# Fewer and larger gathers of an expert's weights, and four steps moved, in a two-layer attention and expert kernel

## The chip, the cores and the metric

One Trainium2 chip, all 8 NeuronCores. Cores 0 to 3 lie on one die, 4 to 7 on the other. Every core runs the same program on its own half of one sequence (four sequences of 4096 tokens, 2048 tokens per core); the cores exchange nothing. The metric is the device time of the slowest core in microseconds, median of several runs.

## The reference, cut to what matters

```python
# x: (4, 4096, 1024); 16 heads, 16 query/key features per head, 64 values per head
q, k, v = x @ Wq.T, x @ Wk.T, x @ Wv.T
qf, kf = feature_map(q), feature_map(k)      # layernorm over 16, all products of two: 256 features
# causal linear attention with z = q . cumsum(k):  o / (z + 1e-10)
x1 = layernorm(x + o @ Wo.T)
# expert of a sequence, from its last token:
sel = argmax(softmax(gelu(x1[:, -1] @ Wp1 + bp1) @ Wp2 + bp2))
h = gelu(x1 @ W1[sel] + b1[sel])             # 1024 -> 2048
out = (h @ W2[sel] + b2[sel]) @ Wo2 + bo     # 2048 -> 1024 -> 1024
y = layernorm(x1 + 0.3 * out)
```

W1 holds 8 experts of 1024x2048, W2 8 experts of 2048x1024, in float32. Which expert a sequence takes is known only once its last token has been through the attention layer, so the kernel fetches the weights by an index that it computes.

## The kernel before, in words

A core's 2048 tokens are 16 blocks of 128 (NO = 16). Every engine has its own program, written out by hand; semaphores are the only order between them, and each engine takes its instructions in the order written.

Stage 1 (to about 205 us) projects the other half's and the own blocks and sums the linear-attention state. Stage 2, the attention stage (about 205 to 387 us on core 3), is a loop over the 16 blocks. In step i, TensorE (PE) computes the output of block i (`output`, L501 to L512), transposes keys and queries of block i+2 (`kq`, L462 to L465), computes the scores of block i+1 (L482), the output projection of block i-1 (`wo`, L530), and transposes (`oT` L520, `qfT` L472). ScalarE (ACT) copies each result out of PSUM: `kq` at L753, `qfT` at L759, the squared scores at L769, `oT` at L775, and applies the first layernorm of block i-3 (`norm1`, L787), which writes x1 into `vx` and counts up the semaphore `x1`. VectorE (DVE) divides by z (L1059 to L1063), adds the residual (`residual`, L1073, from the buffer `xr`), takes the statistics (L1079 to L1084), turns them into scale and shift (`rstd1`, L1089 and L1091) and builds the query features (L980). GpSimd (POOL) masks the scores in four pieces per block (`masks`, L246, two pieces per call) and copies even and odd heads (`even_odd`, L239).

Three buffers `xr` hold the float32 rows for the residual. SyncE (SP) loads block i's rows (L346) once x1 of block i-3 is written. The router (`router`) works beside steps 0 to 3; its last part on DVE (L1129 to L1133) writes the row numbers `idx` and counts up the semaphore `idx`.

After that POOL fetches the expert's weights, cast from float32 to bf16 on the way, by indirect DMAs ("gathers", DMA_INDIRECT): each takes one row per partition, 128 rows, whose numbers are a column of `idx`. W1 is laid out with 8 rows of 2048 values per partition and comes by 8 gathers (L250, two in each of i = 4 to 7), W2 with 16 rows of 1024 values and comes by 16 (L256, three in each of i = 9 to 12, two in i = 13 and 14). They stand behind the masks and `even_odd` of the step. The biases come by two gathers in i = 4. The target of W1 is the memory of the projection weights; that of W2 is `pre`, which the outputs of the blocks free one after another, hence the wait in `load_w2`.

Stage 3, the expert stage, takes the tokens in four groups of 512 (sc = 0 to 3). Per group PE computes 16 hidden tiles (`hidden`, L649, 8 matmuls each), 8 tiles of the second product (L674, 16 matmuls each) and four blocks of the last (L686); ACT applies GELU (L856), adds the bias (L865) and the last layernorm (L878); DVE adds x1+bias, made ahead by POOL (L306, semaphore `xb`), to the last product (L1189) and takes its statistics. Four PSUM banks (`gb`) go round between PE and ACT. x1 enters transposed: SP issues one DMA transpose per block (L327, `transposes`), for group 0 at i == 8 of its stage-2 loop, all four in a row. PE computes hidden(0, 0) and hidden(0, 1) ahead of the output projection of the last block, `wo(15)`; GELU 0 waits for it, since it writes over Wo. Behind the fourth GELU ACT has the two last first-layer norms.

## Time and profile before

| | |
|---|---|
| timed runs | 685.47, 686.19, 687.53 us (median 686.19) |
| profiled execution: span of the slowest core (core 3) | 684.7 us |
| spans of cores 0 to 7 | 680.8, 680.8, 676.5, 684.7, 675.1, 668.3, 672.0, 665.1 us |
| mean granted TensorE clock of the cores | 0.962 to 0.972 |
| busy on core 3 | PE 613.8 us (90%), DVE 337.9 (49%), ACT 305.3 (45%), POOL 147.2 (21%) |
| chain that ended last | PE 69%, DVE 8%, ACT 8%, issue 4%, DMA 4% |

A span runs from a core's first to its last instruction; what lies around it is the difference to the timed runs, 1.5 us against their median. Durations below are of this one execution. In a timeline a line is: start in us from the span's start, duration in us, engine, source line, operation, output <- inputs with their shapes, how many such instructions were merged, and in brackets the idle time of the engine before them and what ended it. "remote" stands for a releaser that the trace doesn't name. Matmuls are pipelined; their ends are modelled.

### The profile page before, as it was taken

The page shows a single profiled execution, that of the slowest core. Times are in us where ns is not written, and L with a number is a line of the kernel's source. Part 1 is how long each engine was busy: PE and PEld are TensorE (multiplying, and loading weights), DVE is VectorE, ACT ScalarE, POOL GpSimd, SP SyncE. Part 2 cuts the span into 40 slices and gives each one's busy share as a digit, 9 for nine tenths or more (in the row PEclk, how much of TensorE's full clock was granted, in tenths as well). Part 3 has the DMA queues.
Part 4 walks back from the last instruction along what each step waited for, and adds up shares of the span by engine and source line. Part 5 has one row for each costly group of instructions (what it writes and reads, how often), then busy time and mean ns, then how long its engine had stood idle before and what let it go on. Part 6 is the DMA issues. An engine that isn't in the chain of part 4 may idle for free.

```text
span 684.7 us, 12577 instructions; the slowest of 8 cores (665.1 to 684.7 us)
## 1 busy us (share of the span) xinstructions
PE 613.8 (90%) x4283; PEld 313.3 (46%) x4283; DVE 337.9 (49%) x774; ACT 305.3 (45%) x474; POOL 147.2 (21%) x203
## 2 busy tenths in 40 slices
PE   0699999999996996888788889999999999999995
PEld 0355555445554563445444434444444444444442
DVE  5186887788898476576665740016001600160006
ACT  0233333655556565676566365115323542253224
POOL 4000110222123222644545700004000500050000
PEclk9999999999997698999999989999999999999998
DMA  8963493332003001599576730302030304030003
GB/s 142 150 116 58 62 157 46 47 47 40 9 3 123 1 3 35 122 184 151 145 127 126 130 98 1 62 0 94 1 61 1 123 1 62 1 123 1 1 0 154
DMA packets 33293, 48.03 MB, mean 70 GB/s; under 512 B 19648, under 2 KB 19664, under 8 KB 32848
## 3 DMA queue, kind: packets, MB, share of 16 engines
q0 software_dynamic: 9136, 23.09, 21.7%
q1 hardware_dynamic: 24096, 24.15, 13.1%
q8 instruction: 36, 0.59, 0.3%
q14 instruction: 25, 0.20, 0.1%
HBM read 57.71 MB, written 8.39 MB: 97 GB/s over the span
## 4 chain that ended last, share of the span: by engine, by line
PE 69%; DVE 8%; ACT 8%; issue 4%; DMA 4%; DVEq 3%; SPq 2%; another core or an unknown queue 2%; ACTq 0%
PE p L674 16%; PE p L649 14%; PE p L414 13%; PE p L686 7%; PE p L378 5%; PE p L530 3%; DMA cf<-bp 3%; ACT qfT L759 3%; PE p L429 2%; PE p L512 2%; ACT att L769 2%; DVE st L1091 1%; SPq L327 1%; PE p L482 1%
## 5 line engine op out<-in xcount | busy, mean ns | idle before, releaser
L1189 DVE SCALAR_TENSOR_TENSOR xr<-p,feat 128x1024 f32<-128x1024 f32 x8 | 9.8, 1225 | 212.3 <-PE p L686 212.3
L649 PE MATMUL p<-x1T,wproj 128*128 128x512 bf16 x512 | 111.8, 379 | 0.8 <-ACT wo_h L856 0.8
L674 PE MATMUL p<-wo_h,pre 128*128 128x512 bf16 x512 | 111.2, 379 | 0.0
L414 PE MATMUL p<-wproj 128*128 128x512 bf16 x480 | 108.5, 379 | 0.0
L649 PEld LDWEIGHTS p<-x1T,wproj 128*128 128x128 bf16 x512 | 49.8, 98 | 62.0 <-issue 2.5
L674 PEld LDWEIGHTS p<-wo_h,pre 128*128 128x128 bf16 x512 | 50.1, 98 | 60.4
L414 PEld LDWEIGHTS p<-wproj 128*128 128x128 bf16 x480 | 47.0, 98 | 53.7
L707 ACT CAST vx<-p 128x512 bf16<-128x512 f32 x64 | 37.4, 589 | 68.1 <-PE p L414 65.8
L246 POOL TENSOR_SCALAR_AFFINE_SELECT att<-att 128x512 bf16<-128x512 bf16 x64 | 43.2, 695 | 92.9 <-ACT att L769 92.6
L856 ACT ACTIVATE wo_h<-p,cf 128x512 bf16<-128x512 f32 x64 | 42.5, 687 | 43.5 <-PE p L649 43.5
L865 ACT ACTIVATE xn<-p,cf 128x512 bf16<-128x512 f32 x32 | 22.0, 687 | 88.5 <-PE p L674 88.5
L980 DVE TENSOR_TENSOR feat<-xn 128x2048 bf16<-128x2048 bf16 x47 | 60.5, 1286 | 0.5 <-issue 0.5
L306 POOL TENSOR_TENSOR feat<-vx,wproj 128x1024 f32<-128x1024 bf16 x8 | 17.2, 2163 | 183.8 <-DVE st L1207 183.8
L686 PE MATMUL p<-xn 128*128 128x512 bf16 x256 | 55.9, 379 | 0.0
L378 PE MATMUL p<-wproj 128*128 128x256 bf16 (+1 forms) x256 | 47.8, 331 | 2.0 <-DVE att L948 2.0
L530 PE MATMUL p<-wo_h,xn 128*128 128x512 bf16 x128 | 35.3, 427 | 4.8 <-ACT xn L775 4.8
L686 PEld LDWEIGHTS p<-xn 128*128 128x128 bf16 x256 | 25.1, 98 | 30.2
L769 ACT ACTIVATE att<-p 128x512 bf16<-128x512 f32 x64 | 35.6, 612 | 6.1 <-PE p L482 3.2
L753 ACT COPY kq<-p 128x896 bf16<-128x896 bf16 x16 | 14.5, 906 | 46.7 <-remote 24.4
L759 ACT COPY qfT<-p 128x1024 bf16<-128x1024 bf16 x32 | 33.0, 1030 | 4.7 <-PE p L472 4.7
L878 ACT ACTIVATE qfT<-xr,st 128x1024 f32<-128x1024 f32 (+1 forms) x16 | 19.4, 1214 | 29.7 <-DVE st L1174 29.7
L378 PEld LDWEIGHTS p<-wproj 128*128 128x128 bf16 x256 | 23.0, 99 | 19.6 <-issue 3.2
(187 smaller groups left out, 800.5 us busy)
## 6 DMA issues: line engine op xcount, KB each, us to landing
xr<-xres SPq DMA_DIRECT2D x16, 512.0 KB
out<-qfT SPq DMA_DIRECT2D x15, 512.0 KB, 2.7
wproj<-xo POOLq DMA_DIRECT2D x16, 256.0 KB, 6.4
wproj<-xw POOLq DMA_DIRECT2D x16, 256.0 KB, 3.8
wproj<-wv POOLq DMA_DIRECT2D x4, 512.0 KB, 17.6
wo_h<-wo POOLq DMA_DIRECT2D x1, 2048.0 KB, 19.4
xn<-wo POOLq DMA_DIRECT2D x2, 1024.0 KB, 13.6
pre<-wk SPq DMA_DIRECT2D x4, 256.0 KB, 4.9
```

The lines of the kernel that those rows point to most:

```text
L246: eng.affine_select(a4, a4, pattern=[[0, 4], [1, 128]], compare_op=ALU.is_ge, fill=0.0, base=0, channel_multiplier=-1).then_inc(s["mask"], 1)
L378: ins = eng.matmul(qkb[n % 2][:, c0:512], x[:, 128 * k:128 * (k + 1)], wqk3[:, k, c0:512], start=(k == 0), stop=(k == 7))
L414: ins = eng.matmul(vb[n % 3], x[:, 128 * k:128 * (k + 1)], wv3[:, k, 512 * w:512 * (w + 1)], start=(k == 0), stop=(k == 7))
L530: ins = eng.matmul(pp[n % 2][:, 512 * w:512 * (w + 1)], OT[i % 2][:, 128 * k:128 * (k + 1)], WO[:, 1024 * k + 512 * w:1024 * k + 512 * (w ...
L649: ins = eng.matmul(g, W1E[:, 2048 * k + 128 * ft:2048 * k + 128 * (ft + 1)], x1t3[:, k, :], start=(k == 0), stop=(k == 7))
L674: ins = eng.matmul(g, W2E[:, 1024 * f + 128 * dt:1024 * f + 128 * (dt + 1)], HSB[:, 512 * f:512 * (f + 1)], start=(f == 0), stop=(f == 15))
L686: ins = eng.matmul(pp[n % 2][:, 512 * w:512 * (w + 1)], RT[:, 512 * k + 128 * tc:512 * k + 128 * (tc + 1)], WO2[:, 1024 * k + 512 * w:1024 ...
L707: eng.copy(v3[:, 8 * w:8 * (w + 1), 0:64], vb[n % 3].rearrange("p (h c) -> p h c", c=64)).then_inc(s["v"], 1)
L759: eng.copy(QFT[:, 2048 * (i % 2) + 1024 * half:2048 * (i % 2) + 1024 * (half + 1)], t).then_inc(s["t"], 1)
L769: eng.activation(att[i % 2][:, 512 * u:512 * (u + 1)], sb[n % 2], AF.Square, scale=0.25).then_inc(s["s"], 1)
L856: eng.activation(HSB[:, 512 * ft:512 * (ft + 1)], g, AF.Gelu, bias=CF[:, C_B1 + ft:C_B1 + ft + 1]).then_inc(s["g"], 1)
L980: return eng.tensor_tensor(dst.rearrange("p (h d i) -> p h d i", d=8, i=16), window(x, 0, [[24, 16], [0, 8], [1, 16]]), window(x, 0, [[24, ...
```

## The change

The weights' tables get rows four times as long, so that one gather brings four of the former rows of each partition: W1 comes by two gathers of 128 rows of 32 KB, W2 by four of 16 KB (bytes in float32; half of that in bf16 at the target). The index columns and their factors follow. On POOL a gather now stands between the two mask calls of a step: W1 in i = 4 and 6, b1 and b2 in i = 5 and 7, W2 in i = 8, 10 and 12, and its last one behind the loop. The x1+bias sums begin only when all 16 x1 are written. SP issues the transposes of group 0 one by one in i = 6 to 9, each behind that step's load of `xr`. On ACT the last two first-layer norms stand behind all 16 GELUs of group 0. Counts that PE waits for follow the new numbers of gathers.

```diff
-        ("W1", [E * 1024, F]), ("W2", [E * F, D]), ("b1", [E * 128, 16]), ("b2", [E * 128, 8]),
+        ("W1", [E * 256, 4 * F]), ("W2", [E * 512, 4 * D]), ("b1", [E * 128, 16]), ("b2", [E * 128, 8]),
...
             def load_w1(k):
-                eng.indirect_dma_start(W1E[:, 2048 * k:2048 * (k + 1)], None, d["W1"],
+                eng.indirect_dma_start(W1E[:, 8192 * k:8192 * (k + 1)], None, d["W1"],
                                        bass.IndirectOffsetOnAxis(ap=idx[:, k:k + 1], axis=0)).then_inc(s["w1"], 16)
             def load_w2(f):
-                eng.wait_ge(s["p_ps"], p_o((2048 * (f + 1) - 1) // 2600, 1) + 1)
-                eng.indirect_dma_start(W2E[:, 1024 * f:1024 * (f + 1)], None, d["W2"],
+                eng.wait_ge(s["p_ps"], p_o((8192 * (f + 1) - 1) // 2600, 1) + 1)
+                eng.indirect_dma_start(W2E[:, 4096 * f:4096 * (f + 1)], None, d["W2"],
                                        bass.IndirectOffsetOnAxis(ap=idx[:, 8 + f:9 + f], axis=0)).then_inc(s["w2"], 16)
...
-            for i in range(NO):
-                if i + 1 < NO:
-                    masks(i + 1, 0)
-                    masks(i + 1, 2)
+            def gathers(i):
+                if i == 4:
+                    eng.wait_ge(s["idx"], 1)
+                if i in (4, 6):
+                    load_w1((i - 4) // 2)
+                elif i in (8, 10, 12):
+                    load_w2((i - 8) // 2)
+                if i in (5, 7):
+                    nm, off, n = (("b1", C_B1, 16), ("b2", C_B2, 8))[(i - 5) // 2]
+                    eng.indirect_dma_start(CF[:, off:off + n], None, d[nm],
+                                           bass.IndirectOffsetOnAxis(ap=idx[:, 24:25], axis=0)).then_inc(s["bias"], 16)
+            for i in range(NO - 1):
+                masks(i + 1, 0)
+                gathers(i)
+                masks(i + 1, 2)
                 if i + 3 < NO:
                     even_odd(i + 3)
-                if i == 4:
-                    eng.wait_ge(s["idx"], 1)
...
-                if 4 <= i < 8:
-                    load_w1(2 * i - 8)
-                    load_w1(2 * i - 7)
-                if i in (9, 10, 11, 12):
-                    for f in range(3 * (i - 9), 3 * (i - 9) + 3):
-                        load_w2(f)
...
+            eng.wait_ge(s["p_ps"], p_o(NO - 1, 1) + 1)
+            load_w2(3)
+            eng.dma_start(WO2[:, 0:4096], d["wo2"][:, 0:4096]).then_inc(s["wo2_0"], 16)
+            eng.dma_start(WO2[:, 4096:8192], d["wo2"][:, 4096:8192]).then_inc(s["wo2_1"], 16)
             eng.wait_ge(s["bo"], 1)
             eng.wait_ge(s["t_ps"], T_AT["qfT", 2 * NO - 1] + 1)
+            eng.wait_ge(s["x1"], NO)
             for i in range(NO):
-                eng.wait_ge(s["x1"], i + 1)
...
-                if i == 8:
+                eng.dma_start(xr[i % 3], d["xres"][128 * i:128 * (i + 1), :]).then_inc(s["xr%d" % (i % 3)], 16)
+                if 6 <= i < 10:
                     eng.wait_ge(s["t_ps"], T_AT["rt", 1] + 1)
-                    transposes(0)
-                eng.dma_start(xr[i % 3], d["xres"][128 * i:128 * (i + 1), :]).then_inc(s["xr%d" % (i % 3)], 16)
+                    transposes(0, i - 6, i - 5)
...
-                    if sc == 0 and ft == 3:
-                        std1(NO - 2)
-                        std1(NO - 1)
-                        norm1(NO - 2)
-                        norm1(NO - 1)
+                if sc == 0:
+                    std1(NO - 2)
+                    std1(NO - 1)
+                    norm1(NO - 2)
+                    norm1(NO - 1)
```

## Rows read from the trace of the kernel before

**Rows 1.** Timeline of ACT, core 3, line L753: start and duration in us.
```profile
269.36 0.91 ACT L753 COPY kq<-p 128x896 bf16<-128x896 bf16 x1 [6.11 <-PE p L465]
...
312.85 0.91 ACT L753 COPY kq<-p 128x896 bf16<-128x896 bf16 x1 [3.48 <-remote]
321.43 0.91 ACT L753 COPY kq<-p 128x896 bf16<-128x896 bf16 x1 [1.68 <-PE p L465]
...
365.39 0.91 ACT L753 COPY kq<-p 128x896 bf16<-128x896 bf16 x1 [3.48 <-remote]
```

**Rows 2.** Timeline of ACT, core 7, line L753.
```profile
266.64 0.91 ACT L753 COPY kq<-p 128x896 bf16<-128x896 bf16 x1 [6.14 <-PE p L465]
...
310.26 0.91 ACT L753 COPY kq<-p 128x896 bf16<-128x896 bf16 x1 [1.68 <-PE p L465]
321.69 0.91 ACT L753 COPY kq<-p 128x896 bf16<-128x896 bf16 x1 [4.54 <-PE p L465]
...
347.96 0.91 ACT L753 COPY kq<-p 128x896 bf16<-128x896 bf16 x1 [1.70 <-PE p L465]
```

**Rows 3.** Timeline of PE, core 3, lines L649 and L674 (first expert matmuls).
```profile
387.84 3.62 PE L649 MATMUL p<-x1T,wproj 128*128 128x512 bf16 x16
...
402.23 10.52 PE L649 MATMUL p<-x1T,wproj 128*128 128x512 bf16 x48
413.34 13.97 PE L649 MATMUL p<-x1T,wproj 128*128 128x512 bf16 x64 [0.59 <-ACT wo_h L856]
427.15 27.79 PE L674 MATMUL p<-wo_h,pre 128*128 128x512 bf16 x128
```

**Rows 4.** Timeline of PE, core 7, first L649.
```profile
367.97 3.62 PE L649 MATMUL p<-x1T,wproj 128*128 128x512 bf16 x16
```

**Rows 5.** Timeline of all engines, core 3, one attention step with gathers.
```profile
288.96 0.97 POOL L250 DMA_INDIRECT wproj<-W,idx  x1 [0.15 <-issue]
...
289.87 0.22 PE L465 MATMUL p<-ident,feat 128*128 128x128 bf16 x1
...
292.06 0.91 ACT L753 COPY kq<-p 128x896 bf16<-128x896 bf16 x1 [3.50 <-remote]
```

**Rows 6.** Timeline of all engines, core 7, the same place of another step.
```profile
338.08 0.97 POOL L256 DMA_INDIRECT pre<-W,idx  x1 [0.16 <-issue]
...
338.99 0.22 PE L465 MATMUL p<-ident,feat 128*128 128x128 bf16 x1
...
339.35 0.91 ACT L753 COPY kq<-p 128x896 bf16<-128x896 bf16 x1 [1.68 <-PE p L465]
```

**Rows 7.** Timeline of all engines, core 3, seam to the expert stage.
```profile
385.35 4.33 POOL L306 TENSOR_TENSOR feat<-vx,wproj 128x1024 f32<-128x1024 bf16 x2
...
385.92 7.95 DVE L1091 SCALAR_TENSOR_TENSOR st<-st 128x1 f32<-128x1 f32 x1
...
396.25 6.14 PE L530 MATMUL p<-wo_h,xn 128*128 128x512 bf16 x16 [4.79 <-ACT xn L775]
```

**Rows 8.** Timeline of DVE, core 7, the residual add that waited for its rows.
```profile
317.98 1.22 DVE L1073 TENSOR_TENSOR xr<-xr,p 128x1024 f32<-128x1024 f32 x1 [2.85 <-DMA xr<-xres]
```

**Rows 9.** Timeline of all engines, core 7: norm1, mask pair, add of one step.
```profile
341.12 1.25 ACT L787 ACTIVATE vx<-xr,st 128x1024 bf16<-128x1024 f32 x1
...
341.50 1.55 POOL L246 TENSOR_SCALAR_AFFINE_SELECT att<-att 128x512 bf16<-128x512 bf16 x2
...
344.94 1.22 DVE L1073 TENSOR_TENSOR xr<-xr,p 128x1024 f32<-128x1024 f32 x1 [0.68 <-PE p L530]
```

**Rows 10.** DMA views (packets, MB, share): core 3, 85:96; core 7, 284:287; core 5.
```profile
q0 software_dynamic: 97, 1.59, 93.6%
...
q0 software_dynamic: 74, 0.29, 66.1%
q1 hardware_dynamic: 78, 0.28, 31.6%
...
xr<-xres SPq DMA_DIRECT2D x16, 512.0 KB, 4.6
```

More of the change, by code:

```diff
@@ L199, in _ @@
             eng.iota(io[:, 0:16], pattern=[[-32, 4], [-8, 4]], base=0, channel_multiplier=1)
-            eng.iota(io[:, 16:24], pattern=[[1, 8]], base=0, channel_multiplier=8)
-            eng.iota(io[:, 24:40], pattern=[[1, 16]], base=0, channel_multiplier=16)
+            eng.iota(io[:, 16:24], pattern=[[1, 8]], base=0, channel_multiplier=2)
+            eng.iota(io[:, 24:40], pattern=[[1, 16]], base=0, channel_multiplier=4)
             eng.iota(io[:, 40:48], pattern=[[1, 8]], base=8, channel_multiplier=0).then_inc(s["iota"], 1)
@@ L273, in _ @@
+            for i in range(NO - 1):
+                masks(i + 1, 0)
+                gathers(i)
+                masks(i + 1, 2)
                 if i + 3 < NO:
                     even_odd(i + 3)
-                if i == 4:
-                    eng.wait_ge(s["idx"], 1)
-                    eng.indirect_dma_start(CF[:, C_B1:C_B1 + 16], None, d["b1"],
-                                           bass.IndirectOffsetOnAxis(ap=idx[:, 24:25], axis=0)).then_inc(s["bias"], 16)
-                    eng.indirect_dma_start(CF[:, C_B2:C_B2 + 8], None, d["b2"],
-                                           bass.IndirectOffsetOnAxis(ap=idx[:, 24:25], axis=0)).then_inc(s["bias"], 16)
@@ L281, in _ @@
-                if 4 <= i < 8:
-                    load_w1(2 * i - 8)
-                    load_w1(2 * i - 7)
-                if i in (9, 10, 11, 12):
-                    for f in range(3 * (i - 9), 3 * (i - 9) + 3):
-                        load_w2(f)
-                if i == 13:
-                    for f in range(12, 14):
-                        load_w2(f)
-                if i == 14:
-                    for f in range(14, 16):
-                        load_w2(f)
-                    eng.wait_ge(s["t_ps"], T_AT["kq", 10] + 1)
-                    eng.dma_start(WO2[:, 0:4096], d["wo2"][:, 0:4096]).then_inc(s["wo2_0"], 16)
-                    eng.dma_start(WO2[:, 4096:8192], d["wo2"][:, 4096:8192]).then_inc(s["wo2_1"], 16)
+            eng.wait_ge(s["p_ps"], p_o(NO - 1, 1) + 1)
@@ L323, in _, with transposes @@
             eng.dma_start(WP1, d["wp1"]).then_inc(s["wp"], 16)
-            def transposes(sc):
-                for tc in range(4):
+            def transposes(sc, t0=0, t1=4):
+                for tc in range(t0, t1):
                     eng.dma_start_transpose(x1t3[:, :, 128 * tc:128 * (tc + 1)],
@@ L654, in _ @@
             eng.wait_ge(s["s"], 4 * NO)
-            eng.wait_ge(s["w1"], 8 * 16)
+            eng.wait_ge(s["w1"], 2 * 16)
             eng.wait_ge(s["xt"], 64)
@@ L667, in _ @@
                 if sc == 0:
-                    eng.wait_ge(s["w2"], 16 * 16)
+                    eng.wait_ge(s["w2"], 4 * 16)
                 for dt in range(8):
@@ L1125, in router @@
                     eng.drain()
-                    eng.tensor_scalar(rtf[:, 218:219], rtf[:, 217:218], 1024.0, None, ALU.mult)
-                    eng.tensor_scalar(rtf[:, 219:220], rtf[:, 217:218], 2048.0, None, ALU.mult)
+                    eng.tensor_scalar(rtf[:, 218:219], rtf[:, 217:218], 256.0, None, ALU.mult)
+                    eng.tensor_scalar(rtf[:, 219:220], rtf[:, 217:218], 512.0, None, ALU.mult)
                     eng.tensor_scalar(rtf[:, 220:221], rtf[:, 217:218], 128.0, None, ALU.mult)
@@ L1248 @@
         wp1=rows(Wp1), bp1=bp1.reshape(NAV, 1), wp2=Wp2, bp2=bp2.reshape(1, E),
-        W1=np.ascontiguousarray(W1.reshape(E, 8, 128, F).transpose(0, 2, 1, 3).reshape(E * 1024, F)),
-        W2=np.ascontiguousarray(W2.reshape(E, 16, 128, D).transpose(0, 2, 1, 3).reshape(E * F, D)),
+        W1=np.ascontiguousarray(W1.reshape(E, 8, 128, F).transpose(0, 2, 1, 3).reshape(E * 256, 4 * F)),
+        W2=np.ascontiguousarray(W2.reshape(E, 16, 128, D).transpose(0, 2, 1, 3).reshape(E * 512, 4 * D)),
         b1=np.ascontiguousarray(b1.reshape(E, 16, 128).transpose(0, 2, 1).reshape(E * 128, 16)),
```

2 lines of the change are left out of this document (removed).

## The prediction

> **What bounds the kernel now.** The chain of waits comes first: TensorE (PE) carries most of it, so where PE is fed without a gap (the expert stage, from about 402 us) only its matmuls count, and where it waits, the wait is the price. Next are two timelines of one instruction, ScalarE's (ACT) copy at L753. It runs once per step of the attention stage, so two of them lie one step apart. On core 3, the slowest, two neighbouring copies lie 8.58 us apart (312.85 to 321.43), yet nine steps take 96.03 us (269.36 to 365.39), 10.7 each [rows 1]. On core 7 (span 665.1 us by the page) the same nine take 81.32 us (266.64 to 347.96) [rows 2]. From the last copy to the first expert matmul (L649) core 3 needs 22.45 us and core 7 20.01 [rows 1 to 4]. So a slow core loses 14.7 + 2.4 = 17.1 us in this stage on work that is identical.
>
> Where it goes is seen in one step of each core. On core 3 PE's last transpose (L465) ends at 290.09 and the copy that waits for it starts at 292.06: 1.97 us late, releaser "remote"; a gather had started on POOL at 288.96 [rows 5]. On core 7 a gather starts just as far ahead (338.08), the transpose ends at 339.21 and the copy starts at 339.35: 0.14 us [rows 6]. The short step of core 3 (312.85 to 321.43) is the one beside whose copy POOL issues no gather (i == 8 has none). I read this as: on the slow cores a burst of gathers holds PE's completions back for almost 2 us, and what stands right behind, in this placement, is the copy that everything waits for.
>
> The third place is the seam to the expert stage. VectorE's (DVE) scale step L1091, of 128x1 elements, takes 7.95 us (385.92 to 393.87), just while POOL runs its first four x1+bias sums (2.16 us each, from 385.35 on). Behind it wait ACT's norm, the oT copy and PE, which after two hidden tiles idles 4.79 us and then runs the sixteen L530 matmuls in 6.14 us, 384 ns each, at the 1.2 GHz level [rows 7]; the 48 L649 matmuls behind them take 219 ns each, at 2.4 GHz [rows 3].
>
> **The change, part by part.**
>
> *Gathers.* 26 become 8: two for W1, four for W2, two for the biases. Each costs POOL 0.95 us [rows 5, 6], before and after, and POOL is no bound: it waits for ACT's scores on both sides. What counts is the burst: at most one gather per step, behind the first mask pair instead of behind the even_odd copies. With the copy's start as K (core 7, K = 339.35), the first pair ends at K+3.7 (341.50 + 1.55) [rows 9], so the gather runs from K+3.8 to K+4.8. If the hold goes, a core like 3 gains all 17.1 us. What one gather costs in the new place, no row shows. PE's completions due there are those of wo and of the qfT transposes; bounds 0 and 1.97 us (the lateness above) for each of seven (three W2 and two W1 in the loop, two biases), 0 to 13.8 in all. At K+3.8 ACT and DVE still have work of their own ahead of what a late completion would release (DVE's add starts at K+5.6 [rows 9]), so I go near the lower end, 0.3 each, 2.1. The last W2 gather and both wo2 loads come behind the last output; two former W2 gathers stood there as well, and PE's next need of W2 is the end of the hidden tiles, 427.15 against 387.84 for their start [rows 3].
>
> *x1 transposes.* The four in one spot of SP's queue (i == 8, ahead of the xr load) become one in each of i = 6 to 9, behind the load. On core 7 the residual add at 317.98 had waited 2.85 us for its xr rows [rows 8], and that step took 11.43 us (310.26 to 321.69) [rows 2] against 8.58. Core 7's 81.32 us contain this stall, so its 2.85 us come on top of the 14.7. If the load comes late for another reason, the stall stays; that is the next part.
>
> *Large packets.* A gathered row is now 16 KB in the destination for W1 and 8 KB for W2, formerly 4 and 2. On core 3 the wo load of 16 KB rows had 97 packets in 11 us at 93.6% of 16 engines: 1.70 us each. On core 7, with W1 gathers and other loads side by side, queue 0's 74 packets (4 KB) took 66.1% of 3 us, 0.43 each, and queue 1's 78 packets 31.6%, 0.19 each: one for one [rows 10]. An xr load has 8 packets per engine. It is issued as norm1 ends, at K+3.0 (341.12 + 1.25), 0.8 us ahead of the gather, and is needed by the add one step later, K+8.6+5.6 = K+14.2 [rows 9]: 11.2 us. Fully interleaved it takes 8 x (1.70 + 0.19) = 15.1 us, and 3.1 more around the packets (an estimate: core 5 gives 4.6 us to landing for an xr load [rows 10], less 8 x 0.19), together 18.2: 7.0 late. With its lead it has sent some packets before the gather's first ones come: late by 0 at best. This meets two loads, xr(4) and xr(6), 0 to 7.0 each; I take 2.0 each, nearer to the end that the lead speaks for, and 0.5 in all for PE at the lower clock level after the stalls: 4.5. For W2's 8 KB packets (about half of 1.70, 0.85): 8 x 1.04 + 3.1 = 11.4 against 11.2, at the brink: 0.2 for each of three, 0.6. The BO load and the transposes run behind on the same queue, with more than a step to spare.
>
> The Trainium skill ("DMA: Bandwidth & Descriptors", Queues, rings and completion order) says that a DMA engine takes its queues in turn and drains a whole packet from one before it goes to the next. The equal packet counts of [rows 10] agree. By that rule without any lead both loads would be 7 us late, and the time would be the first rival's.
>
> *Sums wait for every x1; norms 14 and 15 behind all 16 GELUs.* The first four sums leave 385 us, so L1091 takes what a scale step takes elsewhere (well under 1 us) and norm, oT copy and wo(15) follow while PE is in its two hidden tiles. From the first hidden tile to the third core 3 needs 402.23 - 387.84 = 14.39 us. Without gap and at full clock it is 3.62 for the two tiles and 16 x 0.219 = 3.5 for wo(15), 7.1; I take a gain of 7.2. PE's 0.59 us at 413.34 for a GELU, due to the two norms (and table loads) behind the fourth, goes as well [rows 3]: together 7.8. What is late next: x1 is complete only after the 16 GELUs. The hidden tiles would end near 427.15 - 7.8 = 419.3 and the norms some 6 us later (an estimate: two of 1.25 as L787 in [rows 9], a DVE round trip, a table load); then four sums take 8.6 us, to 434. The first output sum needs them only after the 128 L674 matmuls (27.79 us [rows 3]), at 447. ACT's RT copies wait the same 6 us while PE has four banks of 16 matmuls, 13.9 us. Both are covered; without cover it would be 6 us once. POOL, held by its wait on x1, has nothing else to do but those sums.
>
> **Sum**, against the span of 684.7 us: 17.1 + 2.9 + 7.8 = 27.8 gained, 2.1 + 4.5 + 0.6 = 7.2 paid, net 20.6. The timed runs (median 686.19) lie 1.5 above this span, so 686.2 - 20.6 = **665.6 us**.
>
> **The rivals.**
>
> *The loads stand behind the 16 KB packets in full.* For it: the one-for-one counts [rows 10]. Against: the lead of 0.8 us. Two stalls of 7.0 and 1.0 for PE's clock, 15.0 instead of 4.5: 676.1 us.
>
> *The hold moves along with the gather.* For it: nothing in [rows 5] ties it to L753; it may catch the qfT transposes instead. 13.8 instead of 2.1: 677.3 us.
>
> *Gathers aren't what parts core 3 from core 7*, and the change doesn't do what it says. For it: core 7 gathers alike and has no hold [rows 6]. Against: core 3's short step without a gather [rows 1]. Left are 2.9 + 7.8 - 5.1 = 5.6: 680.6 us.
>
> *Slower: the hold grows with the row.* Place: the six weight gathers beside PE's completions on the slow cores. If the hold belongs to moving a row and not to issuing it, rows of four times the size hold 4 x 1.97 = 7.9 us, six times 47.3, against 27.8 gained: 705.7 us. It decides from 27.8 / 6 = 4.6 us per gather on. Against it: in [rows 5] the copy is let go 3.1 us after the gather's start, and 0.5 MB takes 8 packets of 0.43, 3.4 us, on each engine alone, so the hold ends before the rows have landed.
>
> **How the numbers follow.** Forecast case 0.60 (no costs at all gives 658.4; its own range 656 to 672), full load stalls 0.14, moved hold 0.11, gathers not the cause 0.07, slower 0.05, gains and costs that cancel 0.03. Range 655 to 679: it takes in the first three and leaves out 0.15 and a little of the forecast's own tails. This kernel's measurement can tell about 0.3% (2 us) from no change. Faster 0.92, same 0.03, slower 0.05.
>
> **What would show it.** Right: L753 copies 8.6 us apart on cores 0 to 3, the idle time before them ended by PE L465 instead of "remote"; no long L1091; PE without a gap from the first L649 to the end of the hidden tiles; no L1073 wait on an xr load near 318 us. Wrong: L1073 waits of several us on xr one step after each W1 gather (the load stalls); ACT's L759 or L769 late behind PE in gather steps (a moved hold); steps of 10.4 us that stay, with cores 3 and 7 still 15 us apart (the reading of the hold); and for the seam, x1 so late that L1189 waits for POOL.

## The result, and the profile after

The changed kernel takes 706.88 us (median of six executions, 702.69 to 713.99), the kernel before 685.83 in the same session (684.68 to 695.59): a ratio of 1.029, 95% interval 1.025 to 1.033. I had forecast 665.6. Ratios here compare only executions in which no die stands out; medians are over all executions, since the stalls told below can make a die stand out too.

By core, the profiled execution is already odd. The view of the cores gives span and granted TensorE clock:

```profile
core 1: 659.6 us, clock 0.974
core 2: 699.4 us, clock 0.949
core 3: 704.5 us, clock 0.940
...
core 6: 653.1 us, clock 0.977
```

Core 6 is 12 us faster than the best core before (665.1). Eight cores run the same program on equal shapes, and 51 us lie between them. So the gains are in, and something hits some cores and spares others.

Core 6 first. Its copies L749 (L753 before; nearly every line behind the gathers is 4 lower, SP's xr load is L338 instead of L346) and its first expert matmuls:

```profile
265.55 0.91 ACT L749 COPY kq<-p 128x896 bf16<-128x896 bf16 x1 [6.15 <-PE p L461]
...
344.78 0.91 ACT L749 COPY kq<-p 128x896 bf16<-128x896 bf16 x1 [1.71 <-PE p L461]
364.80 3.62 PE L645 MATMUL p<-x1T,wproj 128*128 128x512 bf16 x16
```

Nine steps take 79.23 us, against 96.03 [rows 1] and 81.32 [rows 2], and PE is the releaser everywhere. No core shows "remote" any more.

Core 3 in the same view:

```profile
294.16 0.91 ACT L749 COPY kq<-p 128x896 bf16<-128x896 bf16 x1 [1.96 <-PE p L461]
321.50 0.91 ACT L749 COPY kq<-p 128x896 bf16<-128x896 bf16 x1 [20.43 <-PE p L461]
358.31 0.91 ACT L749 COPY kq<-p 128x896 bf16<-128x896 bf16 x1 [29.30 <-PE p L461]
```

Two steps of 27.3 and 36.8 us instead of 8.6. What PE had waited for stands in DVE's timeline, the residual add, and behind it in SP's, where the DMA issues are:

```profile
353.66 1.22 DVE L1069 TENSOR_TENSOR xr<-xr,p 128x1024 f32<-128x1024 f32 x1 [27.59 <-DMA xr<-xres]
```

```profile
287.91 1.99 SPq L323 DMA_TRANSPOSE x1T<-vx  x1
297.25 0.33 SPq L338 DMA_DIRECT2D xr<-xres  x1
297.68 47.45 SPq L323 DMA_TRANSPOSE x1T<-vx  x1
345.22 0.88 SPq L338 DMA_DIRECT2D xr<-xres  x1
```

A transpose sits on SP for 47.45 us; before, the longest took 5.3 us. The xr load ahead of it, issued at 297.25, is late as well. The view of line L338 between 280 and 300 us sums it up (from issue to landing):

```profile
DMA to landing us min/median/max: 17.9/37.1/56.3
```

And the windows view of core 3 (busy us with instruction counts by engine, PE's clock, DMA share of the 16 engines, GB/s):

```profile
290.00:300.00 10.00, 8.96 (x103) 5.60 (x101) 6.83 (x17) 7.25 (x12) 5.04 (x8) 1.00 1.90 106
300.00:310.00 10.00, 0.00 (x0) 0.00 (x0) 1.22 (x1) 1.06 (x2) 1.31 (x4) 0.63 0.78 20
```

This is the reading to keep: the DMA engines are busy (0.78) and move 20 GB/s. They aren't short of work or of bandwidth; their packets take long. The DMA view of the second window says whose (packets, MB, share of 16 engines' time):

```profile
q1 hardware_dynamic: 145, 0.04, 70.5%
```

That is 0.78 us for a packet of queue 1, mostly the transpose's 256 bytes. On core 6, between 290.2 and 292 us, 925 packets of this queue took 115.3%, 0.04 us each (shares add up to more than 100% where packets of one engine overlap).

PE on core 3 is idle meanwhile, and its granted clock falls to 0.63. Core 6, with the same transposes beside the same gathers, has none of it.

The seam, core 3, PE, then DVE's last scale steps, ACT's table load for the two late norms, and POOL's sums:

```profile
416.18 3.62 PE L645 MATMUL p<-x1T,wproj 128*128 128x512 bf16 x16
419.64 3.62 PE L526 MATMUL p<-wo_h,xn 128*128 128x512 bf16 x16
423.09 24.34 PE L645 MATMUL p<-x1T,wproj 128*128 128x512 bf16 x112
...
414.17 0.16 DVE L1087 SCALAR_TENSOR_TENSOR st<-st 128x1 f32<-128x1 f32 x1
...
448.23 1.28 ACT L776 ACT_TABLE_LOAD   x1
...
452.94 4.24 POOL L302 TENSOR_TENSOR feat<-vx,wproj 128x1024 f32<-128x1024 bf16 x2 [37.50 <-ACT vx L783]
```

From the first to the third hidden tile it is 6.91 us instead of 14.39 [rows 3], the scale step 0.16 instead of 7.95 [rows 7], and L645 runs through without a wait. On core 6 the first output sum (L1185) waits for PE's L682 and not for POOL. The seam did what it was to do.

### The profile page after: what moved, and what is told of

It is laid out like the page before. It is cut to its first block, busy times and chain, and to the rows that moved or that the text cites. A ratio compares the mean times of both kernels' runs of the same rounds, so it can differ in the third digit from the quotient of the medians.

```text
span 704.5 us, 12532 instructions; the slowest of 8 cores (653.1 to 704.5 us)
## 1 busy us (share of the span) xinstructions
PE 608.2 (86%) x4283; PEld 314.1 (45%) x4283; DVE 330.0 (47%) x774; ACT 302.8 (43%) x472; POOL 135.9 (19%) x185
## 4 chain that ended last, share of the span: by engine, by line
PE 74%; issue 6%; DVE 5%; DMA 5%; ACT 4%; another core or an unknown queue 4%; DVEq 2%; SPq 1%; ACTq 0%
PE p L645 16%; PE p L670 16%; PE p L410 13%; PE p L682 7%; PE p L526 5%; PE p L374 5%; DMA cf<-bp 3%; PE p L425 2%; DMA xr<-xres 2%; ACT qfT L755 1%; PE p L478 1%; PE p L497 1%; PE p L508 1%; ACT att L765 1%
## 5 line engine op out<-in xcount | busy, mean ns | idle before, releaser
L645 PE MATMUL p<-x1T,wproj 128*128 128x512 bf16 x512 | 111.6, 379 | 0.0
L1185 DVE SCALAR_TENSOR_TENSOR xr<-p,feat 128x1024 f32<-128x1024 f32 x8 | 9.8, 1224 | 190.6 <-PE p L682 190.6
L645 PEld LDWEIGHTS p<-x1T,wproj 128*128 128x128 bf16 x512 | 49.9, 98 | 60.9 <-issue 1.1
L246 POOL TENSOR_SCALAR_AFFINE_SELECT att<-att 128x512 bf16<-128x512 bf16 x64 | 49.5, 797 | 140.2 <-ACT att L765 140.2
L410 PEld LDWEIGHTS p<-wproj 128*128 128x128 bf16 x480 | 47.0, 98 | 53.6
L497 PE MATMUL p<-pre,qfT 128*128 128x65 bf16 x256 | 15.2, 205 | 58.3 <-DVE xr L1069 33.5
L682 PE MATMUL p<-xn 128*128 128x512 bf16 x256 | 55.9, 379 | 0.0
L302 POOL TENSOR_TENSOR feat<-vx,wproj 128x1024 f32<-128x1024 bf16 x8 | 17.1, 2140 | 173.6 <-DVE st L1203 136.1
L749 ACT COPY kq<-p 128x896 bf16<-128x896 bf16 x16 | 14.5, 906 | 78.5 <-PE p L461 78.5
L1069 DVE TENSOR_TENSOR xr<-xr,p 128x1024 f32<-128x1024 f32 x16 | 19.5, 1220 | 56.1 <-DMA xr<-xres 46.3
L497 PEld LDWEIGHTS p<-pre,qfT 128*128 128x128 bf16 x256 | 12.1, 106 | 59.9 <-issue 59.8
L682 PEld LDWEIGHTS p<-xn 128*128 128x128 bf16 x256 | 25.1, 98 | 30.2
```

Source lines behind the costliest of these rows:

```text
L246: eng.affine_select(a4, a4, pattern=[[0, 4], [1, 128]], compare_op=ALU.is_ge, fill=0.0, base=0, channel_multiplier=-1).then_inc(s["mask"], 1)
L410: ins = eng.matmul(vb[n % 3], x[:, 128 * k:128 * (k + 1)], wv3[:, k, 512 * w:512 * (w + 1)], start=(k == 0), stop=(k == 7))
L645: ins = eng.matmul(g, W1E[:, 2048 * k + 128 * ft:2048 * k + 128 * (ft + 1)], x1t3[:, k, :], start=(k == 0), stop=(k == 7))
L682: ins = eng.matmul(pp[n % 2][:, 512 * w:512 * (w + 1)], RT[:, 512 * k + 128 * tc:512 * k + 128 * (tc + 1)], WO2[:, 1024 * k + 512 * w:1024 ...
```

## The experiments

My theory after this: transposes (256-byte packets on queue 1) in flight together with the gathers (queue 0) make both queues crawl, and the xr loads on queue 1 with them. Rivals: the large packets alone delay the loads; the seam or the gathers' new place costs the time. The groups of runs below ran on different chips, each beside the kernel before; between groups the ratios compare better than the microseconds. First four kernels, beside 688.74 us for the kernel before.

**All four transposes where no gather is in flight.**

```
                 eng.dma_start(xr[i % 3], ...)
-                if 6 <= i < 10:
+                if i == 13:
                     eng.wait_ge(s["t_ps"], T_AT["rt", 1] + 1)
-                    transposes(0, i - 6, i - 5)
+                    transposes(0)
```

> The changed kernel with its four x1 transposes in one block at i == 13 of SP's loop, behind that step's xr load; the last gather of the loop is issued in i == 12. Theory T (a transpose's 256-byte packets on queue 1 in flight beside the 16 KB packets of a gather on queue 0 make both queues crawl, and the xr load in front of them lands some 50 us late): no transposes run during a W1 gather, so xr loads land within 14 us, L1069 has no wait above 5 us, and the time is 655 to 664 us. Rival P (the large packets alone delay the loads): xr(5) and xr(7) still land 30 us or more late, 690 to 705 us. Rival S (the seam or the new places of the gathers cost the time): no change, 700 to 712 us.

668.46 us (665.04 to 671.91), ratio 0.973 (0.965 to 0.981). On core 3 the transposes and on core 4 the worst wait that is left:

```profile
L323 SPq DMA_TRANSPOSE x1T<-vx x4: 1292/1774/3050, 356.7 to 362.6; - x4
```

```profile
310.10 1.22 DVE L1069 TENSOR_TENSOR xr<-xr,p 128x1024 f32<-128x1024 f32 x1 [8.78 <-DMA xr<-xres]
```

The place of the transposes in SP's order is worth 38 us. Rivals P and S fall. The time is above the range that the theory gave (655 to 664), and one wait is above its 5 us, for the loads behind the 16 KB packets still come late: two waits, 2.83 and 8.78 us, on core 4.

**The block as before, at i == 8, ahead of the load.**

```
+                if i == 8:
+                    eng.wait_ge(s["t_ps"], T_AT["rt", 1] + 1)
+                    transposes(0)
                 eng.dma_start(xr[i % 3], ...)
-                if 6 <= i < 10:
...
```

> The changed kernel with the four transposes where the kernel before has them: one block at i == 8, ahead of the xr load. The second W1 gather (issued in i == 6) is mostly landed by then, the first W2 gather (8 KB packets) is issued beside them. Theory T: the loads of i == 6 and 7 land in time, but the block can still meet the W2 gather: 660 to 690 us, and any stall stands at xr(8), not at xr(7). Rival P (packets alone): as the changed kernel, 695 to 712 us, with the stall at xr(7). Rival S: no change, 700 to 712 us.

675.83 us (672.96 to 739.82), ratio 0.982 (0.976 to 0.989). POOL starts the first W2 gather in the step of the block, the four transposes together hold SP for 13 to 24 us, and the load of i == 8 is issued behind them. The step that needs it is 14 to 25 us long on all cores; on core 6 L1069 waits 16.02 us there.

**The kernel before, with the transposes alone spread** (the edit of the change's SP part, nothing else).

> The kernel before with one edit: the four x1 transposes one by one in i = 6 to 9, each behind its xr load. The gathers stay 2 and 4 KB per packet, eight of them in i = 4 to 7. Theory T, if the packet size of the gather sets the price: a step or two get a few us longer or the 2.9 us stall goes, 682 to 692 us. If instead the transposes beside any gather cost the 27 us stalls: 700 us or more, with an L1073 wait of over 15 us on xr in some core.

698.63 us (696.32 to 704.33), ratio 1.019 (1.009 to 1.028). Core 7, SP and DVE:

```profile
305.94 17.09 SPq L327 DMA_TRANSPOSE x1T<-vx  x1
```

```profile
330.98 1.22 DVE L1073 TENSOR_TENSOR xr<-xr,p 128x1024 f32<-128x1024 f32 x1 [12.56 <-DMA xr<-xres]
```

Spreading the transposes makes the old kernel slower as well, with its 4 KB packets. So 16 KB packets aren't needed for a stall. It is smaller here (up to 19.7 us a transpose, 48.6 there); whether that is the packet size isn't shown, as the gathers' number and place differ too. I had not expected 699 from 4 KB packets under my first wording.

**The kernel before, with the seam part alone** (sums wait for x1 of all blocks, norms 14 and 15 behind the 16 GELUs).

> The kernel before with the seam part alone: x1+bias sums wait for every x1, norms 14 and 15 behind all 16 GELUs. My prediction's term: 7.8 us less, 676 to 681 us, the scale step L1091 at the seam under 1.5 us instead of 7.95, and no gap of PE between the second and the third hidden tile. Rival S: the late x1 makes L1185/L1189 or the RT copies wait, 686 to 695 us.

684.18 us (median of six, 676.75 to 693.38), ratio 0.990 (0.984 to 0.996). The three executions that the ratio rests on are 676.75 to 679.39 us, where I expected 676 to 681. Rival S is out.

The next four ran beside 688.09 us.

**Plain copies in place of the transposes**, at the same four places of the changed kernel.

```
-                    eng.dma_start_transpose(x1t3[...], vx[4 * sc + tc][:, 0:1024])
+                    eng.dma_start(x1t3[...], vx[4 * sc + tc][:, 0:1024].rearrange("p (k t) -> p k t", k=8))
```

> The changed kernel in which the four DMA transposes of the first token group are plain copies of the same 128x1024 values between the same tiles, in runs of 256 bytes, at the same places of the same queue (the transposing itself is left out for this group). Theory T as 'any packets of 256 bytes beside a gather's large ones': the stalls stay, an L1069 wait of 20 us or more on several cores, 695 to 715 us. Theory T2, 'only the transposing DMA does it': no such wait, each copy has landed within some 20 us as the xr loads do, 660 to 675 us.

664.02 us (663.56 to 665.95), ratio 0.966 (0.960 to 0.973). Core 3, the copies' line:

```profile
L325 SPq DMA_DIRECT2D x1T<-vx x4: 606/606/707, 286.9 to 314.0; - x4
...
DMA to landing us min/median/max: 5.1/10.0/12.8
```

The same bytes in small packets at the same places cost nothing. "Any packets of 256 bytes" falls; it takes the transposing DMA. And these copies do meet the gather half sent, as the stalled transposes will turn out to: on the eight cores 20 to 655 of the first copy's 1024 packets are out when the gather's first row packet starts.

**Plain loads in place of the weight gathers.**

```
-                eng.indirect_dma_start(W1E[...], None, d["W1"], bass.IndirectOffsetOnAxis(ap=idx[:, k:k + 1], axis=0))
+                eng.dma_start(W1E[...], d["W1"][128 * k:128 * (k + 1), :])
```

> The changed kernel with the weight gathers as plain loads of the same size from the first expert's rows, in the same places and on the same queue (the choice of the expert is left out for the weights; the two bias gathers stay). Theory T, if a gather is nothing but its packets: transposes beside the loads stall as in the changed kernel, L323 up to 27 us or more on some core, 690 to 715 us. Rival (it takes the indirect DMA): transposes of 2 to 8 us, 655 to 675 us.

669.45 us (662.73 to 707.39; four of the five up to 671.73), ratio 0.975 (0.967 to 0.984). Core 4, line of the transposes, then the windows view:

```profile
L321 SPq DMA_TRANSPOSE x1T<-vx x4: 1334/2906/9298, 290.1 to 318.7; - x4
...
DMA to landing us min/median/max: 5.9/13.2/20.3
```

```profile
290.00:300.00 10.00, 8.81 (x98) 5.43 (x99) 7.15 (x18) 7.35 (x11) 4.56 (x8) 1.00 1.04 223
300.00:310.00 10.00, 9.30 (x102) 5.62 (x101) 7.83 (x23) 8.32 (x13) 5.38 (x8) 1.00 0.99 148
```

148 GB/s where the changed kernel's core 3 has 20. My expectation for this one was wrong. But the run doesn't show that it takes an indirect DMA, for the order of the packets changed with it. The DMA view of core 4 from the issue of the first transpose (290.1) to its first packet (295.2), all packets and queue 0:

```profile
DMA packets 347, 1.40 MB, mean 274 GB/s; under 512 B 51, under 2 KB 54, under 8 KB 331
...
q0 software_dynamic: 25, 0.26, 34.0%
```

Though issued 0.1 us later, the plain load is already moving its 16 KB packets before the transpose has sent one; on the eight cores it is ahead by 1.2 to 1.7 us. A plain load's first row packet starts 2.4 to 3.7 us after its issue, the gather's in the changed kernel 3.0 to 5.5. So this kernel has the order that is harmless with gathers too, as e15_one_after_gather will show, and a plain load that starts beside a half-sent transpose was not run. The Trainium skill ("DMA: Bandwidth & Descriptors", Rules for kernel authors) says, where it tells how to keep transposes from corrupting each other, that a transpose beside ordinary DMAs needs nothing. In time, this run agrees for plain loads in the order that it has (transposes of 10.2 us at most over all cores); beside the changed kernel's gathers a transpose took up to 48.6 us, and there the measurement decides.

**What the gathers' number is worth, without transposes beside them**: the 26 gathers of before, with the seam and the late transposes.

```
 before.py with: eng.wait_ge(s["x1"], NO) ahead of the sums; std1/norm1 of 14, 15 behind all GELUs
+                if i == 13:   transposes(0)   (behind the xr load, instead of i == 8)
```

> The kernel before with the seam part and the transposes in one block at i == 13 behind the xr load; the 26 gathers stay as they are. It differs from e1_late only in the gathers. By my prediction's reading the held cores keep their steps of 10.3 us in every gather step: a die with copies 10 us apart, some 12 to 17 us behind the other die, 676 to 680 us. Rival (the gathers' number is worth nothing): equal to e1_late within 2 us, 666 to 670.

679.29 us (674.64 to 701.30), ratio 0.988 (0.979 to 0.997), against 668.46 of e1_late. Copies L751 on core 3:

```profile
267.74 0.91 ACT L751 COPY kq<-p 128x896 bf16<-128x896 bf16 x1 [6.14 <-PE p L463]
...
300.27 0.91 ACT L751 COPY kq<-p 128x896 bf16<-128x896 bf16 x1 [3.39 <-remote]
...
361.44 0.91 ACT L751 COPY kq<-p 128x896 bf16<-128x896 bf16 x1 [3.39 <-remote]
```

93.70 us for nine steps; core 5 takes 79.05. The view of the cores gives the dies' medians:

```profile
die 0 (median of its cores): 672.4 us, clock 0.969
die 1 (median of its cores): 657.9 us, clock 0.973
```

14.5 us between the dies: the hold is real and goes with the old gathers. Whether it is their number, the rows' size or their place behind `even_odd`, no run tells apart: all three changed together. It doesn't belong to cores 0 to 3: in e3_spread_only and e4_seam_only cores 4 to 7 had the steps of 10 us and more that "remote" ends, and 0 to 3 didn't. It goes with the chip: in the timed runs of the kernel before, cores 4 to 7 are the longer ones on two chips and 0 to 3 on two others.

**W1 in four gathers instead of two.**

```
-                if i in (4, 6):
-                    load_w1((i - 4) // 2)      # 32 KB rows
+                if 4 <= i < 8:
+                    load_w1(i - 4)             # 16 KB rows
```

> e1_late with W1 in four gathers of 16 KB rows (8 KB in the destination), one in each of i = 4 to 7, and the bias gathers in i = 9 and 11. In e1_late the xr loads behind a W1 gather still land after 12 to 21 us, and core 4 has an L1069 wait of 8.78 us. If the packet size sets that (8 packets of the load wait for one gather packet each), half the size brings the landings to 7 to 11 us and the waits under 2 us: 660 to 666 us. Rival (the gather's bytes in flight set it, not its packets): landings as before and in more steps, 668 to 674 us.

666.54 us (665.98 to 714.57), ratio 0.970 (0.961 to 0.978). Fewer waits on xr in the gathers' steps (none on cores 0, 3 and 4), but 5.56 us once on core 7. Against e1_late the intervals overlap; this one decides nothing by itself.

Three more beside 685.91 us.

**The bias row's load out of the gathers' steps.** On top of e8_four_w1:

```
-                if i == 6:
+                if i == 9:
                     eng.dma_start(BO, d["bo"].broadcast_to([128, D]))     # SP
-                if i == 10:
+                if i == 13:
                     eng.wait_ge(s["m0"], 16)                              # DVE scales it
```

> e8_four_w1 with the 0.5 MB load of the output bias row (BO) at i == 9 of SP's loop instead of i == 6, and DVE's scaling of it at i == 13 instead of 10. In e8_four_w1 the loads xr(5) and xr(6) still land 14 to 16 us late on cores 5 to 7 and L1069 waits 2.8 to 5.6 us once. If the bytes in flight at once set that, 0.5 MB less gives 2 to 3 us of it back: 662 to 666 us. Rival (only the gathers' own backlog counts, BO is nothing): 666 to 667.

659.59 us (658.04 to 662.25), ratio 0.961 (0.956 to 0.966): the best kernel here, and more than the 2 to 3 us that I expected (666.54 to 659.59, in two groups; by the ratios some 6 us). Core 3:

```profile
279.34 0.91 ACT L749 COPY kq<-p 128x896 bf16<-128x896 bf16 x1 [1.68 <-PE p L461]
...
348.00 0.91 ACT L749 COPY kq<-p 128x896 bf16<-128x896 bf16 x1 [1.68 <-PE p L461]
```

Eight steps in 68.66 us, 8.58 each, though nearly each has a gather; it is so on all eight cores (spans 651.0 to 656.3). About 1 us of the gain isn't the load: from the first of the nine copies to the first L645, a core without xr waits takes 99.3 us in e8_four_w1 (core 0) and 98.0 to 99.0 here, as DVE's scaling of the row has left a step that was 1 us longer for it. The wait that is left, that of the last block's add (10.06 us on core 3), is covered by the hidden tiles.

**A single transpose, in mid gather**: the second one in i == 7, the others in i == 13.

> The changed kernel with a single transpose beside the gathers, the second one, in i == 7 behind the xr load (while the W1 gather of i == 6 is in flight); the other three go to i == 13. Theory T, each transpose stalls for itself: this one alone takes 20 us or more on several cores, the L1069 wait behind it stays, 685 to 705 us. Rival (it takes a string of them, or the first W2 gather beside them): 668 to 672 us as e1_late.

664.28 us (663.37 to 667.96), ratio 0.969 (0.963 to 0.974). No stall. "Each transpose stalls for itself" is wrong.

**The four transposes from ACT's queue.**

```
                 oT(i)
+                if 6 <= i < 10:
+                    eng.wait_ge(s["x1"], i - 5)
+                    eng.dma_start_transpose(x1t3[...], vx[i - 6][:, 0:1024]).then_inc(s["xt"], 16)
```

> The changed kernel with the same four transposes issued from ACT's queue instead of SP's, in i = 6 to 9 behind norm1 and the oT copy. If the stall belongs to SP's ring (packets queue in order behind the transpose), the xr loads land in time, ACT's transposes may be slow unseen, and the time is 662 to 675 us. If transpose and gather hold each other on the DMA engines themselves, xr loads crawl too: L1069 waits of 20 us, 690 to 712 us.

704.90 us, median of ten (685.88 to 745.04). The ratio, 1.002 (0.998 to 1.007), rests on the three best, 685.88 to 690.22 us, and even these are over 20 us above e10_one_transpose in the same group. Core 0, ACT's transposes:

```profile
L824 ACTq DMA_TRANSPOSE x1T<-vx x4: 1247/1552/33393, 290.2 to 353.4; - x4
```

And SP's xr loads (L338, issued between 280 and 310 us) on the same core:

```profile
DMA to landing us min/median/max: 29.2/32.9/36.6
```

Core 0 has a step of 42.5 us, other cores up to 30.0. So it isn't SP's ring: with the transposes on ACT's queue and the gathers on POOL's, the loads on SP's are late all the same. What holds them lies behind the queues. And it holds their own packets, not only their completion: in the 18 us from 313 us SP's queue sends 108 packets on this core, fewer than the 128 of a single xr load, which has landed after 3.4 us elsewhere.

What was left: which arrangement sets it off. In the changed kernel SP issues the transpose of i == 6 (287.91 on core 3) 0.30 us ahead of POOL's W1 gather (288.21), and every core has this lead. In e10_one_transpose the gather was already running. Three kernels beside 686.57 us:

**A single transpose, just ahead of a gather.**

```
-                if 6 <= i < 10:
+                if i == 6:
                     eng.wait_ge(s["t_ps"], T_AT["rt", 1] + 1)
-                    transposes(0, i - 6, i - 5)
+                    transposes(0, 0, 1)
+                if i == 13:
+                    transposes(0, 1, 4)
```

> The changed kernel with a single transpose beside the gathers, the first one, in i == 6: it is issued 0.3 us ahead of POOL's W1 gather of that step. The other three go to i == 13. In e10_one_transpose the lone transpose of i == 7, issued some 9 us after a gather, did not stall. Theory H1 (a transpose crawls when a weight gather starts while it is in flight): this lone one does stall, an L1069 wait of 15 us or more on some cores, 685 to 705 us. Theory H2 (it takes several transposes in the queue): 662 to 668 us as e10.

709.03 us (694.72 to 710.17). One transpose brings the whole loss. Core 0, SP and POOL, then the view of L338 over 286 to 320 us:

```profile
288.34 2.32 SPq L323 DMA_TRANSPOSE x1T<-vx  x1
```

```profile
288.64 0.96 POOL L250 DMA_INDIRECT wproj<-W,idx  x1 [0.16 <-issue]
```

```profile
  DVE xr L1071: 46.0, 2
...
DMA to landing us min/median/max: 22.0/42.4/56.1
```

**Four transposes in the steps without a weight gather** (pairs in i == 7 and 9).

> The changed kernel with the four transposes in two pairs, in i == 7 and i == 9 behind the xr loads: both steps start no weight gather, but one of the step before is in flight. Theory H1: no stall, 662 to 672 us. Theory H2: pairs beside a gather are several in a row, stalls as in the changed kernel, 685 to 710 us.

673.25 us (664.90 to 673.42), ratio 0.979 (0.972 to 0.985). No transpose of 27 to 48 us; but the pair of i == 7 can still be in flight when the W2 gather of i == 8 starts (on core 4 it holds SP from 295.87 to 307.59, and the gather is issued at 304.76). The xr load of i == 8 then lands after 21.9 us, and the step that needs it takes 22.7 (20.5 on core 2). By H1 this is the same cause again, with 8 KB packets; the time is just above the range that I gave, and far below H2's.

**Only the bias row moved in the changed kernel.**

> The changed kernel, transposes spread as there, with only the load of the output bias row (BO) moved from i == 6 to i == 9 and its scaling from i == 10 to 13. If BO's 0.5 MB in the same step as the first transpose is part of the stall: 665 to 680 us. If it is not: 690 to 712 us, L323 still over 20 us on some core.

680.50 us (679.18 to 687.78), ratio 0.994 (0.988 to 1.000). Half an answer: 0.5 us above the first range, by the ratios some 24 us better than the changed kernel (1.029), the stalls fewer and later, but still there (core 4):

```profile
L323 SPq DMA_TRANSPOSE x1T<-vx x4: 1326/5414/30800, 287.0 to 314.5; - x4
```

So the bias row isn't what starts a stall. What it does in i == 6 the packets show: without its 0.5 MB ahead of it in SP's queue, the transpose has 734 to 1013 of its 1024 packets out, on all eight cores, when the W1 gather's first row packet starts; in the changed kernel it is 90 to 999. The stalls that are left (steps of 31.0 us on core 4 and 24.6 on core 2) stand at the W2 gather of i == 8.

The last two change nothing but the order within the step, beside 685.47 us. **One transpose, 2 us behind the gather's issue:**

```
                 if i == 6:
                     eng.wait_ge(s["t_ps"], T_AT["rt", 1] + 1)
+                    eng.wait_ge(s["mask"], 4 * (i + 1) + 3)
                     transposes(0, 0, 1)
```

> e12_one_first with one wait more: before the lone transpose of i == 6 SP waits for the third mask piece of that step, which POOL finishes behind its gather's issue (in the changed kernel 289.9 + 0.6 us against 288.21). So the transpose moves from 0.3 us ahead of the W1 gather to some 2 us behind it, in the same step. Theory H1 (a gather that starts while a transpose is in flight): no stall of 15 us, 662 to 668 us. Rival H3 (what counts is the step: the bias row, the load and a fresh 2 MB gather beside the transpose, in whichever order): 690 to 710 us as e12_one_first.

664.91 us (662.96 to 673.84), ratio 0.970 (0.966 to 0.973). Core 0, POOL, SP and the view of L338, as above:

```profile
291.88 0.97 POOL L250 DMA_INDIRECT wproj<-W,idx  x1 [0.16 <-issue]
```

```profile
294.25 1.73 SPq L323 DMA_TRANSPOSE x1T<-vx  x1
```

```profile
DMA to landing us min/median/max: 3.4/5.9/13.5
```

Core 4 of this execution, the slowest (673.84 us in all), does have a step of 21.5 us, with the xr load of i == 6 landing after 25.4 us and a wait of 12.82. Late loads behind large packets stay, as in e1_late.

**The changed kernel with this wait ahead of each of its four transposes:**

> The changed kernel with its four transposes in i = 6 to 9 as they are, and the same wait for the third mask piece ahead of each: those of i == 6 and 8 then follow the step's weight gather instead of preceding it. By H1 the 27 to 48 us stalls are gone, while a transpose of one step can still be in flight when the next gather starts (that of i == 7 took 12 us to land in e10_one_transpose, against 9 us to the gather of i == 8): 665 to 680 us. By H3: 690 to 712 us.

667.56 us (665.21 to 670.60), ratio 0.974 (0.968 to 0.979). Same step, same bytes, same queues: from 0.3 us ahead of the gather to 2.4 us behind it, 709.03 becomes 664.91 with one transpose, and 706.88 becomes 667.56 with four. H3 falls.

H1, "in flight when a gather starts", is too wide as I worded it. In e16_four_after_gathers the transpose of i == 7 is issued 6 us ahead of the W2 gather and lands behind its start wherever the trace has the landing, and the longest step is 17.9 us. What parts the cases is how much of the transpose is out. It has 1024 packets of 256 bytes and stands behind the xr load in SP's queue: on the changed kernel's cores its first packet starts 2.5 to 5.0 us after its issue, the gather's first row packet 3.0 to 5.5 us after its own. The DMA view of the changed kernel, from the issue of the first transpose to just before the gather's first row packet, core 3 (287.9 to 293.6), then core 6 (287.0 to 292.0):

```profile
DMA packets 597, 1.14 MB, mean 201 GB/s; under 512 B 329, under 2 KB 336, under 8 KB 597
...
q0 software_dynamic: 21, 0.00, 0.3%
```

```profile
DMA packets 1122, 1.05 MB, mean 211 GB/s; under 512 B 921, under 2 KB 921, under 8 KB 1121
...
q0 software_dynamic: 1, 0.00, 0.0%
```

Core 3 is caught with less than a third of the transpose sent, core 6 with nearly all of it. Counted on every core of the changed kernel: 90, 220, 288 and 472 packets out (cores 5, 2, 3, 7), and the transpose lands after 28.0, 53.3, 56.2 and 34.5 us; 962 to 999 out (cores 4, 6, 1, 0), and it lands after 9.6 to 15.8. In e12_one_first 83 to 573 out, 32.4 to 64.2 us. In e15_one_after_gather and e16_four_after_gathers none is out at the W1 gather: 16.4 to 23.4 us. So the changed kernel's cores issue with the same lead of 0.30 us, and which of them is hit goes with the 1 to 2 us by which these first packets vary. It isn't a sharp rule: in e11_act_queue a core with 745 packets out landed after 41.7 us, one with 774 after 9.3; core 0 of the changed kernel stalls in i == 8, where the two DMAs' first packets are 0.1 us apart. And it is read from profiled executions; no run sets the count on purpose.

What stays open: why a half-sent transpose makes the DMA engines crawl, and whether a plain load in the gather's place would do it too.

## Why the prediction was wrong, point by point

**The step that failed** is the last sentence on large packets: "The BO load and the transposes run behind on the same queue, with more than a step to spare." It put two edits side by side, each at no cost, and didn't ask what they do to each other. It failed twice. The transposes beside gathers were priced at nothing and cost some 40 us: 706.88 less the 667.56 of e16_four_after_gathers (beside 685.83 and 685.47 for the kernel before). I had no row of a transpose beside the start of a weight gather, since before they ran in i == 8, the one step without gathers; a bound on both sides was due there, and I gave none. And the BO load, also at nothing, was worth some 5 to 6 us where no transpose ran beside the gathers (e8_four_w1 to e9_bias_row_late, less 1 us for its scaling), and in the changed kernel it put the transpose in the gather's way (e14_bias_row_only).

**The hold on PE's completions** (17.1 gained): right in kind. e7_seam_late still has it and loses 14.5 us between its dies; in every kernel with the new gathers it is gone. The 14.7 of the copies [rows 1, 2] came back as 93.70 - 79.05 = 14.65. (Core 7 was the best of its die before, where nine steps take 81.3 to 88.1 us; 14.7 was the most to be had.) The further 2.4 us up to the first hidden tile too: from the last copy to it, held cores of e7_seam_late take 22.2 to 23.2 us, the others 20.0, and all cores of the changed kernel 20.0 to 20.2. That a burst does it, and not the gathers' place, is argued.

**The hold in the new place** (2.1 paid): nothing. Eight steps with gathers at 8.58 us each in e9_bias_row_late.

**The transposes' stall** (2.9 gained by putting the load ahead): the step of [rows 2] that took 11.43 us is 8.6 in e7_seam_late on core 5, with the transposes at i == 13. In the change itself the gain was buried.

**Loads behind large packets** (4.5 paid, up to 15.0): the right term, sized too small. In e1_late core 3 loses 2.45 + 2.63 + 0.50 = 5.6 us to L1069's waits in the gathers' steps, core 4 11.6, and its 8.78 lies above the 7.0 that I had as the most for one load. I had put it down to packets taken one for one; as far as two runs tell, the bytes in flight count for more: halving the packets left 5.56 us on core 7, taking 0.5 MB out left none in these steps.

**The seam** (7.8 gained): 7.48 from the first to the third hidden tile plus 0.59 for the GELU wait; alone, ratio 0.990. Right, its cover too.

**The rivals.** The "slower" one (705.7 us) has nearly the time, but not the mechanism: it let the hold grow with the row, at each of six gathers, and no hold is left. None of the rivals had the transposes in it. The range and the 0.05 for slower were too sure for a change that puts new pairs of DMAs side by side.

**The sum** would have held without this interaction: e5_copies 664.02, e15_one_after_gather 664.91, e16_four_after_gathers 667.56, forecast 665.6. Part of that is luck, as its misses go both ways: 2.1 paid for a hold that isn't there, too little for the late loads, nothing for the BO load. And it doesn't make the forecast right; the kernel that it was for takes 706.88.

## What to carry to other kernels

Where a change moves two DMAs side by side that no row of the trace has side by side, that pair needs a price of its own, with an upper bound, even if each is free alone. Don't issue a DMA transpose just ahead of a gather; wait until the gather's rows move, or until it has landed. Where cores with the same program part, look at what was queued ahead of the transfer that stalls and how far it had got. And look at the GB/s beside the DMA engines' busy share: busy engines at a tenth of their rate are held, not loaded. A control that swaps one DMA for another can change the order of packets with it: check that the two still meet.

## What was not expected of the hardware

- A transposing DMA that is half sent when an indirect gather's rows start to move: DMA engines 0.78 busy at 20 GB/s and 0.78 us for a packet of its queue (core 3 of the changed kernel), loads landing after 22 to 56 us instead of 3 to 14 (core 0 of e12_one_first and e15_one_after_gather). With plain copies instead of the transposes it isn't there, and from ACT's queue it is. With plain loads instead of the gathers it isn't there either, but they never met a half-sent transpose.
- The Trainium skill ("DMA: Bandwidth & Descriptors", Queues, rings and completion order) says that a completion increment lands only after all earlier writes of that DMA engine, across its queues. No run here tests that, and it isn't what delays the xr loads: in e11_act_queue, with the transposes on another queue, the loads' own packets are as slow (108 in 18 us).
- The hold of PE's completions beside the old gathers (10.3 against 8.6 us a step) picks a die, and which one goes with the chip: 0 to 3 in the profile before and in e7_seam_late, 4 to 7 in e3_spread_only and e4_seam_only.
